# The experts layer of a fused attention and mixture-of-experts kernel: norm row loaded ahead, square roots on GpSimd, unread products, the shared expert's vector work on ScalarE and GpSimd

**Profile.** The page is one execution under the profiler, slowest core; times in us unless marked ns, Lnnn a source line. Parts: engine busy times, 40 slices in busy tenths (PEclk is TensorE's granted clock), DMA queues, the critical chain, the costliest instruction groups (busy, mean ns, idle before and its releaser), DMA issues. The chain is left out here.

```text
span 1531.1 us, 28547 instructions
## 1 busy us (share of the span) xinstructions
PE 1451.1 (95%) x10045; PEld 1280.7 (84%) x10045; DVE 1001.7 (65%) x2377; ACT 844.5 (55%) x1996; POOL 520.6 (34%) x531
## 2 busy tenths in 40 slices
PE   5999997999999999999999999999997987999978
PEld 4899986898998999999999999999986865777757
DVE  4577764787786787786786786786775674222225
ACT  5788874665565565565555555555654201455435
POOL 2112320332332333233233333333333104777750
PEclk8999998999999999999999999999997798999999
DMA  3010100000000000000000000000002903333346
GB/s 116 5 37 2 43 9 22 8 15 8 8 15 8 8 19 4 8 21 1 8 21 2 8 22 1 8 21 1 1 1 66 234 14 110 104 104 102 102 130 224
DMA packets 47817, 62.90 MB, mean 41 GB/s; under 512 B 13360, under 2 KB 34560, under 8 KB 47552
## 3 DMA queue, kind: packets, MB, share of 16 engines
q1 hardware_dynamic: 40096, 40.36, 8.7%
q0 software_dynamic: 7584, 20.72, 4.4%
HBM read 44.41 MB, written 16.65 MB: 40 GB/s over the span
## 5 line engine op out<-in xcount | busy, mean ns | idle before, releaser
L1141 POOL TENSOR_TENSOR a_prob<-a_prob,a_inv 128x256 f32<-128x256 f32 (+6 forms) x224 | 282.5, 1268 | 563.3 <-DVE a_inv L1115 563.0
L1033 ACT ACTIVATE a_pthi<-psum 128x512 fp32r<-128x512 f32 (+3 forms) x384 | 180.0, 491 | 204.2 <-PE psum L997 204.0
L1079 DVE TENSOR_TENSOR a_ptlo<-psum,a_pthi 128x512 fp32r<-128x512 f32 (+3 forms) x384 | 204.2, 550 | 51.8 <-ACT a_pthi L1033 50.9
L1060 ACT ACTIVATE a_prob<-psum,a_nmx 128x256 f32<-128x256 f32 (+6 forms) x224 | 178.0, 795 | 54.4 <-DVE a_nmx L1110 32.7
L1110 DVE TENSOR_REDUCE a_nmx<-psum 128x1 f32<-128x1024 f32 (+7 forms) x256 | 191.2, 753 | 9.0 <-ACT a_prob L1060 0.5
L997 PE MATMUL psum<-ident,a_prob 128*128 128x128 f32 x1120 | 153.9, 274 | 2.9 <-ACT a_prob L1060 2.4
L997 PEld LDWEIGHTS psum<-ident,a_prob 128*128 128x128 f32 x1120 | 129.7, 141 | 11.0 <-ACT a_prob L1060 3.0
L42 PE MATMUL psum<-a_qkhi 128*128 128x512 f32 (+4 forms) x384 | 137.7, 359 | 0.0
L44 PE MATMUL psum<-a_pthi,a_vlo 128*128 128x512 f32 (+3 forms) x384 | 132.7, 345 | 0.0
L43 PE MATMUL psum<-a_ptlo,a_vhi 128*128 128x512 f32 (+3 forms) x384 | 132.5, 345 | 0.0
L42 PE MATMUL psum<-a_pthi,a_vhi 128*128 128x512 f32 (+3 forms) x384 | 132.4, 345 | 0.0
(11 more groups left out here) (331 smaller groups left out, 3989.1 us busy)
## 6 DMA issues: line engine op xcount, KB each, us to landing
e_wr<-picked_rows SPq DMA_DIRECT2D x16, 512.0 KB, 10.9
e_wr<-in_moe_w SPq DMA_DIRECT2D x8, 512.0 KB, 6.1
g_xf<-in_xT SPq DMA_DIRECT2D x8, 256.0 KB, 3.9
x<-g_x SPq DMA_DIRECT2D x8, 256.0 KB, 2.3
aw_in<-in_aw_v SPq DMA_DIRECT2D x8, 256.0 KB, 2.7
aw_in<-in_aw_q SPq DMA_DIRECT2D x8, 256.0 KB, 2.8
aw_in<-in_aw_k SPq DMA_DIRECT2D x8, 256.0 KB, 2.8
aw_in<-in_aw_o SPq DMA_DIRECT2D x8, 256.0 KB, 2.8
```

What stands on the lines that cost most here:

```text
L1033: return nc.scalar.activation(out, of, ACT.Copy, scale=scale)
L1060: return nc.scalar.activation(probs(s)[:, 0:(t + 1) * P], scores(u, t), ACT.Exp, bias=stat(nmx, u, t), accum_out=stat(tot, u, t))
L1079: return nc.vector.tensor_tensor(out, of, hi.bitcast(F32), ALU.subtract)
L1141: nc.gpsimd.tensor_tensor(x, x, stat(inv, u, t).broadcast_to([P, (t + 1) * P]), ALU.mult).then_inc(pool_s, 1)
```

**Timings so far.**

| what | value |
|---|---|
| profiled execution | 1533.03 us, span 1531.1 us |
| TensorE busy over the span | 1451.1 us (95%) |
| VectorE, ScalarE, GpSimd busy over the span | 1001.7, 844.5, 520.6 us |
| from 1230 to 1280 us: TensorE / VectorE busy | 36.92 / 36.86 us of 50 |
| from 1270 to 1300 us: granted clock of the three stretches of 10 us | 0.71, 0.61, 1.00 |
| one chunk of the shared expert without a stop, in the chain of waits | 4.52 us (1209.59 to 1214.11) |
| one expert tile, in the chain of waits | 2.49 us |
| one tile of the tail, in the chain of waits | 1.95 us |
| VectorE's weighted row sum, statistics, aggregate, mean over deviation, output sum of one tail tile | 478, 432, 182, 129, 420 ns |
| a product of 128x256 (plain fp32) in the tail | two instructions, 0.43 us together |
| ScalarE's square of 128x256 and its accumulator read | 404 and 190 ns |
| VectorE's three table operations of one `one_hots`, 1218, 820 and 826 ns, and a fourth | 387 ns |
| GpSimd's power of 128x2, its cast of 128x512 | 731 and 736 ns |

**Task.**

```python
# H=256, E=16 experts, I=176, TOPK=4, shared expert SHI=352
hid = hidden_states + attn_out
x2 = rmsnorm(hid, ln2_w).reshape(-1, h)
probs = jax.nn.softmax(x2 @ gate_w.T, axis=-1)
top_w, top_i = jax.lax.top_k(probs, TOPK)
top_w = top_w / jnp.sum(top_w, axis=-1, keepdims=True)
wfull = jnp.sum(jax.nn.one_hot(top_i, E) * top_w[..., None], axis=1)
gu = jnp.einsum('th,eih->tei', x2, w1)
act = jax.nn.silu(gu[..., :I]) * gu[..., I:]
routed = jnp.einsum('te,teh->th', wfull, jnp.einsum('tei,ehi->teh', act, w2))
sgu = x2 @ sh_gu_w.T
shared = jax.nn.silu(sgu[..., :SHI]) * sgu[..., SHI:] @ sh_down_w.T
out = hid + (routed + shared).reshape(b, s, h)
# and outside: x = x + layernorm(out)
```

**Change tried.** The norm's weight row (`ln2_row`) and the gate weights are loaded at the end of the attention layer, in place of a small load and a product with a diagonal at the start of this one. The square root of the prep moves from ScalarE (Ln, Exp) to GpSimd (add, power). TensorE gets four products of 512 columns ahead of the prep and one of 256 columns in each step, which nobody reads. In the shared-expert stage ScalarE copies the up half out of its bank, GpSimd multiplies, and the sums into `y` go by a copy of ScalarE and an add of GpSimd; VectorE makes only the tables, without waiting for chunks. The tables' products stand at other places of TensorE's list, and three of the gathers ahead of the last multiply. In the tail VectorE adds two of the four expert rows instead of one, TensorE two instead of three, and the add to `x1` moves to GpSimd.

```diff
+    after(sp, *((LAPS - 1, ("v", b, j)) for b in range(2) for j in range(4)))
+    sp.dma_start(keep["ln2_row"][:], dram["cols2"].rearrange("p c -> (p c)").unsqueeze(0).broadcast_to([P, DC * P]))\
+        .then_inc(keep["s_norm_row"], 16)
+    sp.dma_start(keep["gate_w"][:], dram["gate_w"]).then_inc(keep["s_norm_row"], 16)
...
-gw, col = tb("r_gw", [P, DC, E]), tb("r_col", [P, DC])
-ones, diag, wrow = tb("r_ones", [P, P]), x2f_all[:, 1, 0, :], tb("r_wrow", [P, D])
-ss, rstd = tb("r_ss", [P, TT]), tb("r_rstd", [P, TT])
+gw = keep["gate_w"]
+ones = tb("r_ones", [P, P])
+wrow = keep["ln2_row"][:].rearrange("p (n c) -> p c n", c=DC)
+ss, rstd, half = tb("r_ss", [P, TT]), tb("r_rstd", [P, TT]), tb("r_half", [P, 2])
...
+up = [x2t[k][:].rearrange("p i n -> p (i n)") for k in range(2)]
+staged = [x[:].rearrange("p i n -> p (i n)") for x in (x2t[2], junk)]
...
-    sp.dma_start(col[:], dram["cols2"]).then_inc(S["small_loaded"], 16)
-    sp.dma_start(gw[:], dram["gate_w"]).then_inc(S["small_loaded"], 16)
...
+    def root(u):
+        pool.wait_ge(S["squares"], 2 * u + 2)
+        two = slice(2 * u, 2 * u + 2)
+        nc.gpsimd.tensor_scalar(rstd[:, two], ss[:, two], EPS_RMS, None, ALU.add).then_inc(S["padded"], 1)
+        pool.wait_ge(S["padded"], u + 1)
+        nc.gpsimd.tensor_tensor(rstd[:, two], rstd[:, two], half[:], ALU.pow).then_inc(S["rstd"], 1)
+
+    made(nc.gpsimd.memset(half[:], -0.5))
+    root(0)
+    root(1)
...
-    nc.gpsimd.memset(wr[:, :, 2 * GU + D:RW], 0.0).then_inc(S["tails_zeroed"], 1)
...
+        if u + 2 < UN:
+            root(u + 2)
...
+    def shared_act(n):
+        pool.wait_ge(S["s_up"], n + 1)
+        if n >= 2:
+            pool.wait_ge(S["s_down"], n - 1)
+        nc.gpsimd.tensor_tensor(af[n % 2][:], up[n % 2], sg[n % 2][:], ALU.mult).then_inc(S["s_act"], 1)
+
+    def add(t):
+        for i in range(2):
+            pool.wait_ge(S["s_staged"], 2 * t + i + 1)
+            yb = y[:, 4 * t + 2 * i:4 * t + 2 * i + 2, :].rearrange("p t n -> p (t n)")
+            nc.gpsimd.tensor_tensor(yb, yb, staged[i], ALU.add).then_inc(S["s_add"], 1)
...
-    pool.wait_ge(S["index_made"], 1)
-    for k in range(XB):
-        pool.wait_ge(s_rows[k], 16 * len(range(k, UN, XB)))
-    for j in range(AHEAD):
+    for n in range(HC):
+        if n == HC - 1:
+            pool.wait_ge(S["index_made"], 1)
+            for k in range(XB):
+                pool.wait_ge(s_rows[k], 16 * len(range(k, UN, XB)))
+            for j in range(3):
+                gather(j)
+        shared_act(n)
+        if n < 4:
+            nc.gpsimd.memset(wr[:, 4 * n:4 * n + 4, 2 * GU + D:RW], 0.0).then_inc(S["tails_zeroed"], 1)
+        if n % 3 == 1 and n > 1:
+            add(n // 3 - 1)
+    for j in range(3, AHEAD):
         gather(j)
+    add(NB - 1)
     for j in range(NS):
         if j + AHEAD < NS:
             gather(j + AHEAD)
         scatter(j)
+
+    def add_x1(t):
+        pool.wait_ge(S["xn"], t + 1)
+        nc.gpsimd.tensor_tensor(x1[:, t, :], x1[:, t, :], xn[t % 3], ALU.add).then_inc(S["out_sum"], 1)
+
+    pool.wait_ge(s_x1, 16)
+    for t in range(TT):
+        add_x1(t)
...
-    pe.wait_ge(S["diag"], DC)
-    pe.wait_ge(S["constants"], 1)
-    nc.tensor.matmul(bank(7, 0, D), ones[:], diag, start=True, stop=True).then_inc(S["wrow_bank"], 1)
-    pe.wait_ge(S["small_loaded"], 32)
-    pe.wait_ge(S["wrow"], 1)
+    def keep_busy(out, rows):
+        nc.tensor.matmul(out, ident[:], y[:, TT - rows:TT, :].rearrange("p t n -> p (t n)"), start=True, stop=True)
+
+    for _ in range(4):
+        keep_busy(bank(3), 2)
+    pe.wait_ge(keep["s_norm_row"], 32)
     for step in range(UN + 1):
+        keep_busy(bank(3, 0, D), 1)
...
-            pe.wait_ge(S["s_act"], n - 1)
+            pe.wait_ge(S["s_up"], n - 1)
...
-            pe.wait_ge(S["s_add"], 2 * t)
+            pe.wait_ge(S["s_staged"], 2 * t)
...
-        if n >= 6:
-            pairs(n - 6)
+        if 5 <= n <= 8:
+            pairs(2 * (n - 5))
         down_shared(n)
-        if n == 3:
+        if n == 2:
             ranks()
-    pairs(6)
-    pairs(7)
+        if 5 <= n <= 8:
+            pairs(2 * (n - 5) + 1)
...
-        pe.wait_ge(S["first_row"], t + 1)
-        pe.wait_ge(S["diags"], TT * (TOPK - 1))
+        pe.wait_ge(S["rows_added"], 2 * t + 2)
+        pe.wait_ge(S["diags"], TT * (TOPK - 2))
         if t >= 4:
             pe.wait_ge(S["xn"], t - 3)
         out = bank(t % 4, 0, D)
         nc.tensor.matmul(out, ident[:], y[:, t, :], start=True, stop=False)
-        for k in range(1, TOPK):
-            last = nc.tensor.matmul(out, diag_k[k - 1][:, t, :], wide_rows[t][:, k, :], start=False, stop=k == TOPK - 1)
+        for k in range(2, TOPK):
+            last = nc.tensor.matmul(out, diag_k[k - 2][:, t, :], wide_rows[t][:, k, :], start=False, stop=k == TOPK - 1)
...
-    load_ln_exp(nc, act)
-
     def squares(u):
         for i in range(2):
             t = 2 * u + i
             if t >= 2:
                 act.wait_ge(S["squares"], t - 1)
-            nc.scalar.activation(junk[:, i], y[:, t, :], ACT.Square, accum_out=ss[:, t:t + 1])\
-                .then_inc(S["squares"], 1)
-        act.wait_ge(S["squares"], 2 * u + 2)
-        two = slice(2 * u, 2 * u + 2)
-        nc.scalar.activation(rstd[:, two], ss[:, two], ACT.Ln, bias=keep["eps"][:, 1:2], scale=1.0 / D)\
-            .then_inc(S["ln"], 1)
-        act.wait_ge(S["ln"], u + 1)
-        nc.scalar.activation(rstd[:, two], rstd[:, two], ACT.Exp, scale=-0.5).then_inc(S["rstd"], 1)
+            nc.scalar.activation(junk[:, i], y[:, t, :], ACT.Square, scale=1.0 / 16,
+                                 accum_out=ss[:, t:t + 1]).then_inc(S["squares"], 1)
...
+    def stage(t):
+        act.wait_ge(S["s_down"], 3 * t + 3)
+        if t == 0:
+            act.wait_ge(s_rows[2], 16 * len(range(2, UN, XB)))
+        else:
+            act.wait_ge(S["s_add"], 2 * t)
+        for i in range(2):
+            nc.scalar.activation(staged[i], bank(4 + i), ACT.Copy).then_inc(S["s_staged"], 1)
+
     for n in range(HC):
         act.wait_ge(S["s_gu"], n + 1)
         if n >= 2:
             act.wait_ge(S["s_act"], n - 1)
-        nc.scalar.activation(sg[n % 2][:], bank(n % 2), ACT.Silu).then_inc(S["s_silu"], 1)
+        nc.scalar.activation(sg[n % 2][:], bank(n % 2), ACT.Silu)
+        if n < 2:
+            act.wait_ge(s_rows[n], 16 * len(range(n, UN, XB)))
+        nc.scalar.activation(up[n % 2], bank(2 + n % 2), ACT.Copy).then_inc(S["s_up"], 1)
+        if n % 3 == 1 and n > 1:
+            stage(n // 3 - 1)
+    stage(NB - 1)
...
-    dve.wait_ge(S["small_loaded"], 32)
-    for c in range(DC):
-        nc.vector.tensor_scalar(diag[:, c * P:c * P + P], ident[:], col[:, c:c + 1], None, ALU.mult).then_inc(S["diag"], 1)
-    dve.wait_ge(S["wrow_bank"], 1)
-    nc.vector.tensor_copy(wrow[:], bank(7, 0, D)).then_inc(S["wrow"], 1)
-    dve.wait_ge(S["wrow"], 1)
+    dve.wait_ge(keep["s_norm_row"], 32)
...
-    def add(t):
-        dve.wait_ge(S["s_down"], 3 * t + 3)
-        for i in range(2):
-            yb = y[:, 4 * t + 2 * i:4 * t + 2 * i + 2, :]
-            nc.vector.tensor_tensor(yb, yb, bank(4 + i).rearrange("p (i n) -> p i n", i=2), ALU.add)\
-                .then_inc(S["s_add"], 1)
-
     softmax()
     dve.wait_ge(S["constants"], NCONST + 5)
-    for n in range(HC):
-        dve.wait_ge(S["s_silu"], n + 1)
-        if n >= 2:
-            dve.wait_ge(S["s_down"], n - 1)
-        nc.vector.tensor_tensor(af[n % 2][:], bank(2 + n % 2), sg[n % 2][:], ALU.mult).then_inc(S["s_act"], 1)
-        if n % 3 == 1 and n > 1:
-            add(n // 3 - 1)
-        if n < 4:
-            choose(n)
-        if n == 3:
-            chosen()
-        if n == 4:
-            bases()
-            slots()
-        if n >= 5:
-            one_hots(n - 5)
-    one_hots(7)
+    for k in range(TOPK):
+        choose(k)
+    chosen()
+    bases()
+    slots()
+    for h in range(8):
+        one_hots(h)
...
+    def add_row(k, t):
+        if k == 0:
+            dve.wait_ge(s_pick[t], 16)
+        else:
+            dve.wait_ge(S["rows_added"], 2 * t + 1)
         yb = y[:, t, :]
-        nc.vector.scalar_tensor_tensor(out=yb, in0=wide_rows[t][:, 0, :], scalar=wk[:, 0, t:t + 1], in1=yb, op0=ALU.mult, op1=ALU.add)\
-            .then_inc(S["first_row"], 1)
+        nc.vector.scalar_tensor_tensor(out=yb, in0=wide_rows[t][:, k, :], scalar=wk[:, k, t:t + 1], in1=yb, op0=ALU.mult,
+                                       op1=ALU.add).then_inc(S["rows_added"], 1)
 
     def stats(t):
         dve.wait_ge(S["summed"], t + 1)
         nc.vector.scalar_tensor_tensor(out=fnb[:, t:t + 1], in0=mv[:, t, 0:1], scalar=-1.0, in1=frs[:, t:t + 1],
                                        op0=ALU.mult, op1=ALU.mult).then_inc(S["nbias"], 1)
 
-    def add_x1(t):
-        dve.wait_ge(S["xn"], t + 1)
-        nc.vector.tensor_tensor(x1[:, t, :], x1[:, t, :], xn[t % 3], ALU.add).then_inc(S["out_sum"], 1)
-
-    dve.wait_ge(s_x1, 16)
```

(78 more changed lines are left out.)

**Predicted.** VectorE and GpSimd were to bind the prep steps, TensorE the shared-expert stage, VectorE the tail. Terms of -5.5, -4, -11, -2 and -1 us sum to -23.5, taken a little smaller: 1511 us, range 1500 to 1522.

**Outcome.** Change in run time: -0.6%.

The changed kernel takes 1524.49 us (median of 4 runs, 1522.65 to 1526.22) beside 1533.22 us for the kernel before (4 runs): ratio 0.994, 95% interval 0.9923 to 0.9958, that is 8.7 us less, a small change but clear of the noise. The forecast was 1511 us, with a range from 1500 to 1522.

A forecast was written before the change was run, and what follows sets the result against it.

The forecast's parts named there:

- The shared-expert stage: From 1196.67 to 1281.22 us, 84.5 us before: forecast at 73 us, 11 us less.
- The opening: Start of the prep, 1168.24 to 1176.58 us: with the row loaded ahead, first turns start near 1171, 5.5 us less.
- I expect the unread products to hold the clock up: Prep loop: TensorE some 1.65 us a step, VectorE and GpSimd bind at about 2.0 instead of 2.45: 4 us less.
- the way to slower: Half clock, unread products +7 us in the prep, GpSimd's multiply over 2.5 us in the shared-expert stage: near 1541 us; slower 0.03.
- 54 us of chunks: Shared-expert stage: TensorE needs 12 chunks of 4.5 us.
- 6 of ranks and pairs: Shared-expert stage: TensorE needs about 6 us for ranks and pairs.
- 7.5 of boundaries: Shared-expert stage: three boundaries of 2.5 us stay, since a bank is still emptied behind SiLU (8.5 us idle).
- the longer chain: Shared-expert stage: ScalarE's copy and GpSimd's multiply make a 2.7 us chain against 2.6 of gate and up: about 0.3 us a chunk.
- VectorE's tables: Shared-expert stage: about 3.1 us per one_hots, no longer alternating with multiplies and sums.
- GpSimd being slowed beside VectorE: Allowance on the whole sum of -23.5 us: a little less gain is taken for it.
- the clock of the first expert tiles: Start of the expert loop: without the hole near 1275 the clock (0.71, 0.61) stays up, 2 us less.
- the tail: End of the kernel: TensorE falls from 1.95 to about 1.5 us a tile, VectorE needs about 1.9: 1 us less.

**Why the prediction was wrong.**

The direction was right, the size was not: 8.7 us measured where 22 were forecast. The main cause of what was gained is the shared-expert stage, in which VectorE no longer alternates between multiplies and tables. With that stage alone put back the kernel took 1534.5 us, the whole gain gone (ratio to the kernel before 1.0009, interval 1.0000 to 1.0019); by the traces the stage from the first gate product to the first expert product went from 86.5 to 80.2 us. All else in the change came out at about nothing together. The main cause of what was missing is the prep, which turns, splits and gates the normed tiles ahead of that stage: 9.5 us less were forecast for it, and it took 1.8 us more, because TensorE's clock did not stay up, as had been expected, but fell to half in the middle of it, where the added products are only load. The shared-expert stage missed by another 4.7 us.

**The opening.** The forecast was that with the norm row loaded early the first turns come 5.5 us sooner. They started at 1172.4 us in place of 1176.6, 4.2 sooner: the norms of the first step were made at 1171.6 us, but TensorE was in the unread products, the four of 512 columns and the first step's own, until about 1172.5. Then the third step waited for its root. GpSimd makes the table constants and casts the shared weights (1173.96 to 1175.56 us) ahead of that root, which ran at 1176.0 us. TensorE stood idle for 2.7 us, and the third turn came at 1178.0 in place of 1180.2. So 2.3 us of the 4.2 were left.

**The step that failed: "I expect the unread products to hold the clock up".** These are products of TensorE, one of 256 columns in each step, whose results nobody reads; with the clock at its full level a step was to take about 2.0 us in place of 2.45, 4 us off in all. They held it for the first steps only. The granted clock was 1.00 until 1178 us and then 0.50, that is 1.2 GHz, through the rest of the prep. At that clock each unread product of 256 columns is 1.04 us of pure load, and a step takes 3.41 us. From the third turn to the first gate product the prep took 21.1 us in place of 16.4, and from the end of attention 30.9 in place of 29.1, with what the opening gave eaten. With the unread products alone taken out the prep took 26.4 us and the kernel 1519.5. The forecast had named this case, half clock and load, as part of the way to slower, and priced the product 0.86 us (1.04 measured); it should not have made the full clock its likeliest case, since the kernel before showed TensorE busy for 10.00 us of 10 from 1190 to 1200 us at a clock of 0.50: busy time by itself had not raised it.

The idle time was not the reason for the fall. With GpSimd's list reordered so that TensorE was idle for 0.6 us in the 6 us around that place, the clock still fell near 1179 us (kernel 1521.3). With the unread product of each step made 512 columns wide in that kernel, and nothing else changed, it stayed at 1.00 through the whole prep (23.0 us, kernel 1515.7). So unread products can hold the clock here, and the dose was too small. Even then a step took about 2.3 us, not 2.0, as VectorE was busy throughout. And what the held clock is worth against leaving the products out is not shown: no run had the new order of GpSimd's list and no unread products. An estimate for it, the prep of 26.4 us without the products less the 2.6 us that TensorE stood idle in it, is 23.8 us, so at most a small part of the 4 us that were forecast. Whether the wider product holds the clock with the idle time left in was not tried either.

**The shared-expert stage.** The forecast was 11 us less; it came to 6.3, counted up to the first expert product. (The terms that the forecast gives, 54 us of chunks, 6 of ranks and pairs, 7.5 of boundaries and 3.6 for the longer chain, add up to 71.1 us and not to its 73.) Where the gain lies is seen in TensorE's waits: before, it waited 5.9 us at the end of the stage for the last table (`r_tilee`), and in the changed kernel not at all (6.0 us again with the stage put back). The block boundaries gave another 2.3 us, and the waits for the table operations (4.5 us in place of 2.6) and for GpSimd's multiply (0.8) took 2.7 back. The term that was mis-sized is VectorE's tables, taken at 3.1 us for each group of one-hot operations because they had taken that before. They took 4.3 us each (six between 1235.4 and 1260.9 us, about 7 us more in all), as VectorE and GpSimd's multiplies and sums hold each other up. The timeline of the changed kernel, start, duration and line, shows how:

```profile
1235.39 1.22 DVE L1793 TENSOR_TENSOR r_oneB<-r_io,r_lob 128x1024 bf16<-128x1024 bf16 x1 [0.66 <-PE psum L1483]
...
1235.91 1.83 POOL L1356 TENSOR_TENSOR e_af<-e_x2t,e_sg 128x512 f32<-128x512 f32 x1 [3.15 <-ACT e_x2t L1629]
1236.53 1.89 DVE L1796 TENSOR_TENSOR r_eqA<-r_io,r_hib 128x640 bf16<-128x640 bf16 x1
1238.45 0.39 DVE L1798 TENSOR_SCALAR r_oneA<-r_eqA,r_pcol 128x640 bf16<-128x640 bf16 x1
```

GpSimd's multiply starts while VectorE is in its first operation and takes 1.83 us, where it takes 1.27 with VectorE idle (at 1274.41 us). VectorE's second operation is issued at 1236.53, while GpSimd works until 1237.74, and ends at 1238.42, 0.68 us after it: 1.89 us in place of 0.82. So here the one that comes second waits for the end of the other's whole instruction. With GpSimd's multiplies (from the third chunk on) and sums cut to an eighth of their width, so that part of the shared expert's output is left out, the stage took 72.7 us in place of 80.2 and the kernel 1517.3 us; TensorE's waits for the tables, 4.5 us in the changed kernel, were gone. That cut also shortens the multiply itself where TensorE waits for it (0.8 us in the changed kernel, none then), so a little of the 7.5 us is not the contention. The forecast for this stage had thus left out one term: it said in a clause that it takes a little less for GpSimd being slowed beside VectorE, and it is VectorE that lay on the chain.

The Trainium skill, page "SBUF — State Buffer", section "Who interferes with whom", says that a VectorE instruction with two SBUF inputs contends with a GpSimd instruction that reads SBUF, and that whoever issues first has the shared ports for its whole instruction. The operation `r_eqA` has two inputs in SBUF, and the trace agrees: 1.89 us behind the multiply against 0.82 alone. Had it been applied to the new pairing of tables and multiplies, the forecast of the stage would have carried that term.

Two smaller terms of this stage came out better than forecast. The multiply's longer chain cost TensorE 0.8 us in twelve chunks, where 0.3 us a chunk had been allowed. The three block boundaries, at which TensorE waits until the sums of a block have left their banks and which were to stay at 8.5 us of idle time together, cost 6.2.

**The expert tiles and the tail.** Two us were forecast for the clock of the first expert tiles; the loop to the first row sum took 205.5 in place of 206.7 us, 1.2 less. The granted clock from 1270 to 1300 us was 0.93, 1.00 and 1.00, where it had been 0.71, 0.61 and 1.00; with the shared stage put back it was 0.76, 0.56 and 1.00 again and the loop 206.9 us. There the mechanism was right and the size a little less.

For the tail 1 us was forecast, with VectorE at about 1.9 us a tile taking over from TensorE at 1.95. It took 39.7 in place of 41.2 us, and 39.4 with the shared stage put back. That this is near the forecast is in part luck. In the tail of the changed kernel TensorE (first busy time) is as full as VectorE (third):

```profile
1490.00:1500.00 10.00, 9.50 (x44) 7.36 (x44) 9.04 (x30) 5.48 (x18) 3.69 (x5) 1.00 1.03 409
1500.00:1510.00 10.00, 9.17 (x45) 7.16 (x45) 9.01 (x27) 6.69 (x23) 3.63 (x5) 1.00 0.60 208
```

The chain of waits passes both engines, and a store of 8.31 us between them, issued while the DMA engines were full (share 1.03, 409 GB/s):

```profile
1497.80 8.31 DMA outT<-e_out
```

From the first to the last tile's statistics it took 26.6 us in place of 29.5, that is 1.77 us a tile in place of 1.97 and not 1.9: 3.0 us gained. Of these 1.8 were given back behind the last tile: after ScalarE's last copy to the output the span goes on for 4.9 us in place of 3.1, and at the closing barrier SyncE waits 1.9 us for TensorE's queue, where it had waited 0.2. All the variants of the changed kernel show this end (4.8 to 4.9 us); its cause is open.

**What to carry to other kernels.**

Work moved from VectorE to GpSimd is not free for VectorE when both read two operands from the on-chip memory: price it from rows in which the two overlap, and look which of them lies on the chain. Unread products that are to hold TensorE's clock need a run of their own, beside one without any in the same order: at 256 columns a step they cost more than they gave (the kernel was 5.0 us faster without them), at 512 they held the clock and gained 5.5 us on those of 256, and a profile in which TensorE is busy all the time at half clock already says that busy time alone does not raise it. When a stage's start moves earlier, look at what else stands ahead of its second and third step in each engine's list; here nine table constants and two casts ahead of the third root kept TensorE idle for 2.7 us.

**What the runs showed of the hardware.**

TensorE can be recorded as busy without a break and stay at 1.2 GHz: from 1180 to 1202 us in the changed kernel it was busy 2.00 us of every 2 at a granted clock of 0.50, and it rose only after the gate products of 512 columns had begun at 1199.0 us (0.69 in the stretch from 1202 to 1204, 1.00 after it). The Trainium skill, page "TensorE: Matmul & The Clock Gate", section "What's actually happening", has it that "the default state is throttled, and activity releases the throttle"; the trace agrees at the gate products, where the clock rose, while in the prep 19 us of recorded busy time (1180 to 1199) passed without a rise.

VectorE and GpSimd held each other up by whole instructions, in both directions: 1.89 us in place of 0.82 for VectorE, 1.83 in place of 1.27 for GpSimd. It is seen also in an operation of VectorE with one input, `r_oneA` of 128x640: 618 ns in the mean in the changed kernel, 387 before and with GpSimd's multiplies and sums cut.
